# Layer-1 cross attention: the query block folded into the attention block

## The edit

`cross1_queries` is gone; its work stands in the attention Block. TensorE projects query tile 0, the own rows, then query tile 1, and goes on to the first main keys. The queries are turned after the projection of chunk 0. The own attention is spread over steps 1 to 3. The entry's weights lie in `stacks` slots that are not in use yet, other small tiles in `probs`, `halves` and `total`. ScalarE makes the high part of the queries from PSUM while VectorE makes the full value, and ScalarE issues four of the 12 query DMAs. The ones-rows of `stacks` are set slot by slot in steps 1 and 2.

```diff
-            turn_own()
+            project_queries(0)
+            project_own()
+            project_queries(1)
             for n in range(STEPS + 1):            # TensorE
...
                     turn_keys(n - 1)
+                if n == 3:
+                    own_values()
                 for i in range(2, 8):
...
                         keys_values(n, (0, 5, 10, 15, 20, 24)[i - 2], (5, 10, 15, 20, 24, 28)[i - 2])
+                    if n == 1 and i == 3:
+                        own_scores()
+                if n == 0:
+                    turn_queries()
+                    turn_own_keys()
+                if n == 2:
+                    turn_own_probs()
+                if n == 3:
+                    turn_own()
...
+            act.wait_ge(own_loaded, 64)           # ScalarE
+            for a in range(3):
+                entry_rstds(a)
             for n in range(STEPS + 1):
+                if n == 3:
+                    copy_own_probs()
...
+                if n == 1:
+                    place_queries()
+                    own_exps()
                 if n < N:
                     squares_of_keys(n)
                     copy_values(n)
+                    if n == 0:
+                        queries_high(1)
                     keys_rstd(n)
+                    if n == 0:
+                        queries_high(0)
+                        own_keys()
+                if n == 3:
+                    copy_own()
...
-            split_queries()
+            context_rows()                        # VectorE
             for part in range(WEIGHT_PARTS):
                 prepare_weights(0, part)
+            dve.wait_ge(own_loaded, 64)
+            dve.wait_ge(q_projected, 1)
+            heads_normed(0, ps[:, SCORE, :], 0, q_normed)
+            dve.wait_ge(own_projected, 1)
+            heads_normed(1, ps[:, OUT, :], 2, own_k_normed)
+            dve.wait_ge(q_projected, 2)
+            heads_normed(2, ps[:, SCORE + 1, :], 1, q_normed)
+            own_values_masked()
             for n in range(STEPS + 3):
...
+                    if n == 3 and k in (4, 5):
+                        own_biased(k - 4)
...
+                if n == 1:
+                    own_softmax()
                 if n < N:
                     variances(n)
+                if n == 0:
+                    queries_full(0)
...
                 if n < N:
                     keys_normed(n)
+                if n == 0:
+                    queries_full(1)
+                    queries_low()
+                    own_keys_masked()
...
-            sp.wait_ge(q_split, 2)
-            for j in range(HG):
-                heads = queries[:].rearrange("p (g j) s -> p j g s", j=HG)[:, j].bitcast(F32)
-                rows = slice(j * HD, (j + 1) * HD)
-                for place, part in enumerate((q_high, q_high, qT)):
-                    sp.dma_start(heads[place * HD:(place + 1) * HD], part[rows]).then_inc(q_landed, 16)
+            for place, part, made_by in ((0, q_high, high_made), (2, q_low, low_made)):
+                sp.wait_ge(made_by, QT if place == 0 else 1)
+                for j in range(HG):
+                    sp.dma_start(place_of_head(place, j), part[j * HD:(j + 1) * HD]).then_inc(q_landed, 16)
...
-            pool.wait_ge(w_ready, 1)
-            nc.gpsimd.memset(stacks[STACK:SHIFTED, :, :, :].bitcast(F32), 1.0).then_inc(prepared, 1)
-            pool.wait_ge(prepared, 1)
+                if n in (1, 2):                   # GpSimd, in its loop over the steps
+                    pool.wait_ge(klo_done, n)
+                    for slot in (2 * n - 2, 2 * n - 1):
+                        at_least(pool, prepared, slot)
+                        nc.gpsimd.memset(stacks[STACK:SHIFTED, slot].bitcast(F32), 1.0).then_inc(prepared, 1)
+                    pool.wait_ge(prepared, 2 * n)
```

More of the change, by code:

```diff
@@ L101, in layernorm_transposed @@
         logvar, rstd = t.sb("logvar", [P, QT]), t.sb("rstd", [P, QT])
-        xn = t.sb("xn", [P, QT, HID])
+        if xn is None:
+            xn = t.sb("xn", [P, QT, HID])
         turned = t.psum("turned", [P, QT, HID])
@@ L1311, in closes, with cross_attention_1 @@
         return 0 <= p < self.chunks and p % SPAN == SPAN - 1
-def cross1_attention(nc, T, c, probs, qT, q_high, own, attnT, ctxT_hi, ctxT_lo, load_next):
+def cross_attention_1(nc, T, c, ctxT_hi, ctxT_lo, output, load_next):
     GW = 2 * HG * HD
@@ L1334, in cross1_attention @@
         t = Tiles(nc, ctx, "cross1", c["finished"])
+        attnT = output.attnT
+        probs = t.sb("probs", [P, SLOTS, CH])
         w_raw = t.sb("w_raw", [P, CC, GW])
@@ L1342, in cross1_attention @@
         w_mean, b_mean = t.sb("w_mean", [P, CC * HG]), t.sb("b_mean", [2, HG])
-        stacks = t.sb("stacks", [P, STACKS, HG, CH], F32R)
+        with ExitStack() as early:
+            stacks = Tiles(nc, early, "cross1").sb("stacks", [P, STACKS, HG, CH], F32R)
+        entry_w = t.sb("entry_w", [P, STACKS, HG * CH])
         queries = t.sb("queries", [P, H, S], F32R)
@@ L1356, in cross1_attention, with load_entry @@
         total = t.sb("total", [P, 2, S])
+        qT, q_high, xnT = (probs[:, at:at + 2, :].rearrange("p a (b s) -> p (a b) s", s=S) for at in (0, 2, 6))
+        own, q_low = probs[:, 4:6, :], xnT
+        bq, bv, own_v = probs[0:1, 8, :], probs[:, 9, :], probs[:, 10, :].rearrange("p (a n) -> p a n", a=2)
+        mask_v = probs[:, 11, 0:S].rearrange("p (b w) -> p b w", w=HD)
+        yT = probs[:, 11, S:2 * S].rearrange("p (k r t) -> p k r t", k=CC, t=DCA)
+        xn = halves[:, 0:2, :]
+        centered, squared = halves[:, 0:3, :], halves[:, 3:6, :]
+        own_probs, own_probsT = halves[:, 6, :], halves[:, 7, :]
+        own_kT = total[:, 0, :].rearrange("p (g w) -> p g w", g=NG)
+        mask_k = total[:, 1, 0:HG * DCA].rearrange("p (j w) -> p j w", w=DCA)
+        NQ = HID // HD
+        means, sums_sq, logs, rstds = (factor[:, 0, at * 3 * NQ:(at + 1) * 3 * NQ].rearrange("p (a g) -> p a g", g=NQ)
+                                       for at in range(4))
+        best = factor[:, 1, 0:QT * H]
+        wd, bd = entry_w[:, 1].rearrange("p (k n) -> p k n", k=CC), entry_w[0:1, 3, 0:2 * HID]
+        wq = entry_w[:, 2].rearrange("p (k n) -> p k n", k=HC)
+        affine_q = t.sb("affine_q", [P, 4])
+        q_loaded, own_loaded = t.sem("q_loaded"), t.sem("own_loaded")
+        def load_entry(sp):
+            sp.dma_start(wq, T["wq1"].rearrange("(k p) n -> p k n", p=P)).then_inc(q_loaded, 16)
+            sp.dma_start(bq, T["bq1"]).then_inc(q_loaded, 16)
+            sp.dma_start(wd, T["wkv_dca"].rearrange("(k p) n -> p k n", p=P)).then_inc(own_loaded, 16)
+            sp.dma_start(bd, T["bkv_dca"]).then_inc(own_loaded, 16)
+            sp.dma_start(affine_q[:], T["affine1"]).then_inc(own_loaded, 16)
+            sp.dma_start(bv, T["bv1"].to_broadcast([P, HID])).then_inc(own_loaded, 16)
+        layernorm_transposed(nc, c, "norm3", c["x"], xnT, load_entry, xn)
         ps = t.psum("ps", [P, 8, CH])
@@ L1366, in cross1_attention @@
             t.sem, ("w_loaded", "const_loaded", "prepared", "w_ready", "bias_rows_ready", "chain_w"))
-        q_split, q_landed, own_turned, own_copied = map(t.sem, ("q_split", "q_landed", "own_turned", "own_copied"))
+        masks_made, mask_k_steps, mask_v_steps, y_made, entry_chain = map(
+            t.sem, ("masks_made", "mask_k_steps", "mask_v_steps", "y_made", "entry_chain"))
+        q_projected, own_projected, entry_sums, entry_log, entry_rstd = map(
+            t.sem, ("q_projected", "own_projected", "entry_sums", "entry_log", "entry_rstd"))
+        q_normed, q_turned, q_made, high_made, low_made, q_landed = map(
+            t.sem, ("q_normed", "q_turned", "q_made", "high_made", "low_made", "q_landed"))
+        own_k_normed, own_k_turned, own_k_scaled, own_k_masked, own_v_made = map(
+            t.sem, ("own_k_normed", "own_k_turned", "own_k_scaled", "own_k_masked", "own_v_made"))
+        own_scored, own_shifted, own_exped, own_normed, own_p_turned, own_p_copied, own_done, own_made, own_turned, \
+            own_copied = map(t.sem, ("own_scored", "own_shifted", "own_exped", "own_normed", "own_p_turned",
+                                     "own_p_copied", "own_done", "own_made", "own_turned", "own_copied"))
         kv_done, sq_done, v_done, var_done, log_done, rstd_done, kn_done = map(
@@ L1399, in width, with place_of_head @@
             return min(CH, MAIN - p % NCH * CH)
+        def place_of_head(place, j):
+            heads = queries[:].rearrange("p (g j) s -> p j g s", j=HG)[:, j].bitcast(F32)
+            return heads[place * HD:(place + 1) * HD]
         def first_of_span(m):
@@ L1485, in turn_own @@
                 for q in range(QT):
+                    pe.wait_ge(own_made, q + 1)
                     for k in range(HC):
@@ L1489, in turn_own, with project_queries @@
                 last.then_inc(own_turned, 1)
+            def project_queries(q):
+                if q == 0:
```

(150 more changed lines are left out.)

184 lines of the change are left out of this document (5 added, 179 removed).

## The computation

```python
y_dca, y_main = y[:, -16:, :], y[:, :-16, :]
kv_dca = (y_dca @ Wkv_dca + bkv_dca).reshape(b, 16, 2, H, HD)
k_dca, v_dca = _ln(kv_dca[:, :, 0], kn_dca_w, kn_dca_b), kv_dca[:, :, 1]
q = _ln((x @ Wq + bq).reshape(b, s1, H, HD), qn_w, qn_b)        # layernorm per head
kv = ...  # y_main @ Wk + bk, y_main @ Wv + bv
k, v = _ln(kv[..., :HD], kn_w, kn_b), kv[..., HD:]
ctx = _attn(q, k, v) + _attn(q, k_dca, v_dca)                   # two softmaxes, added
return ctx @ Wo + bo
```

## The kernel as it stood

| What | Value |
|---|---|
| median of three runs | 1940.53 us |
| profiled execution, its own time | 1943.73 us |
| its span in the trace | 1942.0 us |
| TensorE matmul (PE) busy | 1722.9 us (89%) |
| VectorE (DVE) busy | 1100.7 us (57%) |
| ScalarE (ACT) busy | 1113.1 us (57%) |
| GpSimd (POOL) busy | 285.6 us (15%) |
| mean granted TensorE clock | 0.921 of full speed |

### Profiler output for the unedited kernel

The page is one execution under the profiler, slowest core; times in us unless marked ns, Lnnn a source line. Parts: engine busy times, 40 slices in busy tenths (PEclk is TensorE's granted clock), DMA queues, the critical chain, the costliest instruction groups (busy, mean ns, idle before and its releaser), DMA issues. The chain is left out here.

```text
span 1942.0 us, 32379 instructions
## 1 busy us (share of the span) xinstructions
PE 1722.9 (89%) x10530; PEld 1340.0 (69%) x10530; DVE 1100.7 (57%) x2642; ACT 1113.1 (57%) x2300; POOL 285.6 (15%) x203
## 2 busy tenths in 40 slices
PE   7689999999999999999998999468999999885554
PEld 6478888888888888888866746257777777543222
DVE  3456655555666555556522511547777767438966
ACT  5367777777777777777732401025666666517622
POOL 2000000000000000000000000024555555501900
PEclk9799999999999999999998989769999999985567
DMA  7000000000000000000062040132222222630000
GB/s 273 3 6 7 3 5 5 3 5 5 5 3 5 5 3 5 5 5 1 4 227 90 24 184 1 49 74 67 73 67 72 66 68 69 225 114 1 2 1 11
DMA packets 53762, 89.41 MB, mean 46 GB/s; under 512 B 9489, under 2 KB 19225, under 8 KB 52514
## 3 DMA queue, kind: packets, MB, share of 16 engines
q1 hardware_dynamic: 53666, 88.17, 14.6%
HBM read 60.88 MB, written 0.52 MB: 32 GB/s over the span
## 5 line engine op out<-in xcount | busy, mean ns | idle before, releaser
L488 PE MATMUL cross_pc_ps<-layer_ctx_hl,cross_pt_hi 128*128 128x512 f32 x1024 | 371.3, 402 | 1.9 <-DVE cross_pt_lo L640 1.8
L640 DVE TENSOR_TENSOR cross_pt_lo<-cross_t_ps,cross_pt_hi 128x512 fp32r<-128x512 f32 x256 | 165.6, 686 | 333.1 <-ACT cross_pt_hi L583 333.1
L490 PE MATMUL cross_pc_ps<-layer_ctx_hl,cross_pt_lo 128*128 128x256 f32 x1024 | 287.0, 280 | 0.0
L488 PEld LDWEIGHTS cross_pc_ps<-layer_ctx_hl,cross_pt_hi 128*128 128x128 f32 x1024 | 192.4, 188 | 47.7 <-ACT cross_pt_hi L583 2.5
L1777 DVE TENSOR_REDUCE cross_chunk_max<-cross_ps 128x1 f32<-128x512 f32 (+1 forms) x256 | 171.8, 684 | 83.1 <-PE cross_ps L1524 81.3
L490 PEld LDWEIGHTS cross_pc_ps<-layer_ctx_hl,cross_pt_lo 128*128 128x128 f32 x1024 | 193.3, 189 | 3.7
L1650 ACT ACTIVATE layer1cross_probs<-cross_ps 128x512 f32<-128x512 f32 x256 | 145.4, 596 | 83.8 <-PE cross_ps L1554 77.3
L571 ACT ACTIVATE cross_probs<-cross_probs,cross_negmax 128x512 f32<-128x512 f32 x256 | 183.7, 732 | 2.3 <-DVE cross_negmax L662 2.3
L550 ACT ACTIVATE cross_sq_hi<-cross_k_ps 128x512 fp32r<-128x512 f32 x128 | 76.5, 598 | 174.4 <-PE cross_k_ps L447 174.4
L651 DVE CUSTOM_DVE_ANT_0 cross_probs<-cross_s_ps,cross_rrms 128x512 f32<-128x512 f32 x256 | 166.0, 684 | 17.4 <-ACT cross_rrms L563 11.8
L1461 POOL TENSOR_TENSOR cross_halves<-layer1cross_probs 128x512 f32<-128x512 f32 x120 | 152.9, 1302 | 11.4 <-ACT layer1cross_probs L1650 11.4
(11 more groups left out here) (362 smaller groups left out, 3628.1 us busy)
## 6 DMA issues: line engine op xcount, KB each, us to landing
cross_stacks<-cross_k_hi SPq DMA_DIRECT2D x256, 64.0 KB, 2.0
cross_stacks<-cross_k_lo SPq DMA_DIRECT2D x128, 64.0 KB, 2.0
queries_wq<-in_wq SPq DMA_DIRECT2D x4, 1024.0 KB, 9.0
queries_raw<-in_ctxT SPq DMA_DIRECT2D x4, 1024.0 KB, 8.1
queries_raw<-in_ctx SPq DMA_DIRECT2D x4, 1024.0 KB, 5.8
layer_rows_w<-in_wo SPq DMA_DIRECT2D x4, 1024.0 KB, 8.4
layer_wide_w<-in_wq_s SPq DMA_DIRECT2D x4, 1024.0 KB, 13.0
layer_rows_w<-in_wo_s SPq DMA_DIRECT2D x1, 4096.0 KB
```

The lines of the kernel that those rows point to most:

```text
L488: nc.tensor.matmul(pc_ps[:, q, :], pt_hi[:, q, cols], ctx_hl[:, tile, :], start=(tile == 0), stop=False)
L490: last = nc.tensor.matmul(pc_ps[:, q, 0:CD], pt_lo[:, q, cols], ctx_hl[:, tile, 0:CD], start=False, stop=(tile == NT - 1))
L640: nc.vector.tensor_tensor(pt_lo[:, q, :], t_ps[:, q, :], pt_hi[:, q, :].bitcast(F32), ALU.subtract).then_inc(ptlo_done, 1)
```

## Expected

It took the chunk walk as TensorE-bound behind a chain of waits. Keys 37 us earlier, less a longer stretch to the row maxima (14 us against 9.4) and 5 us for own work, left 27.5 us off: 1913 us, range 1905 to 1923.

## On the chip

The edit saved 1.0% of the run time.

The kernel takes 1921.90 us after the change (median of four runs, 1918.92 to 1924.99) against 1941.84 us before (also four runs, one more than in the median of 1940.53): a ratio of 0.9897, 95% interval 0.9871 to 0.9923, or 19.9 us less. The profiled execution took 1922.92 us. The median lies inside the forecast range, but 9 us above the likeliest value.

The account below looks back on a forecast made before the run.

Parts of the forecast that it names:

- the forecast range: Whole kernel: 1905 to 1923 us after the change.
- the likeliest value: Whole kernel: 1913 us after the change.
- time taken out of the entry's chain comes off the end: Waits ahead of the long chunk walk delay everything behind them, so shortening them shortens the kernel; faster by over 0.3%: chance 0.94.
- the first scores: End of the pipeline's filling: first scores start near 1297 us in the trace instead of 1324.5.
- first keys 37 us earlier: Stage entry: keys follow the projections directly, weights prepared under them, ready at about 1253 us instead of 1290.
- from the first keys to the first row maxima: Filling: 14 us instead of 9.4, for query work and query DMAs that no longer run ahead of the keys.
- what the own attention costs in its new place: From first row maxima to first scores: 5 us on top of the 24.9 us of before.
- mostly they fill gaps: Filling steps: own scores, softmax, transposes and values mostly fit into idle time, but are given 5 us.
- The feared case: Own attention and query DMAs stay serial, the 27.8 us are paid again in the filling, about 1950 us; slower: chance 0.03.
- the steady walk follows unchanged: Long TensorE-bound walk over the chunks behind the first scores: same work, so the time won ahead of it is kept.
- 27.5 us: Time by which the first scores come earlier, 1297 instead of 1324.5 us, expected off the end.

## Afterwards

### Why the prediction was right, and where it was not

**The main cause.** The kernel is 19.9 us faster because the chain of waits ahead of the first key chunk is shorter; the walk over the 32 chunks behind it runs at the same pace (310.1 us from chunk 5 to chunk 31, before and after). The keys of chunk 5, by which the filling of the pipeline is over, come 24.1 us earlier, measured from the start of the stage; call this the lead. Undoing the change in steps splits it. With the whole attention of the 16 own context rows put back ahead of the first chunk, but in the single Block, the kernel took 1928.0 us and the lead was 17.3 us. With the first weights' preparation put back behind it as well it took 1936.6 us and the lead was 10.7. So 6.8 us of lead come from running the own attention between chunks, 6.6 from preparing the weights under the projections, and the 10.7 that remain from the leaner entry in one Block. What is in that remainder (no meeting of the engines between Blocks, fewer VectorE passes, query copies made while the own attention runs) was not taken apart. By median times, each against the kernel before that ran beside it, the parts are 7.4, 7.9 and 4.6 us; these hold the spread of the tail's clock, told below, as well.

**Right: direction, and the first scores.** The prediction said that time taken out of the entry's chain comes off the end, and forecast the first scores (they start in step 4, the last of the filling) at 1297 us in the trace; they came at 1297.8. That they agree so closely is in part luck: the first keys came 1.4 us earlier than forecast, the stretch from them to the first row maxima was 3.2 us longer, and the one from there to the first scores 0.9 us shorter. Two of its readings are slightly off and change nothing: there are four projections in the entry, not five, and from their end to 1276.5 it is 27.9 us, not 27.8.

**Right in size, incomplete in reason: first keys 37 us earlier.** They were (the high part of chunk 0's keys: 31.07 us after the stage's start instead of 68.25). The prediction credited this to keys that follow the projections directly, ahead of the own attention, and named the early weights without a price. With the own attention ahead of the keys again they still came 15.2 us earlier than before: 6.4 because the weights lay ready, 8.8 because the entry was shorter. That part would have been there without any interleaving.

**Too small: from the first keys to the first row maxima.** Estimated at 14 us, it took 17.2 (1251.6 to 1268.8). The prediction named the query copies, and the trace has them in this stretch: the first key copies stand behind them on the same queue, and TensorE waited 7.3 us for the key copies. No run put the key copies first, so what that order costs is not shown. What it missed is that the weight load of the second head group (group 1) is issued between the two, and that VectorE meets it, in program order, ahead of the own softmax and the second chunk's keys. VectorE waited 8.2 us there. With that load moved ahead of the query copies the stretch took 16.15 us and TensorE still waited 5.4 us for the key copies, but the second chunk's keys followed sooner: the lead grew by 3.7 us and the kernel took 1918.2 us.

**About right: what the own attention costs in its new place.** The steps from the first row maxima to the first scores were given the 24.9 us of before plus 5 for the own attention; they took 29.0, and 23.8 with the own attention left out, so 5.2 is its price there. Over the whole head of the stage it costs more: leaving it out altogether was worth 24.5 us of lead in the kernel before (1917.9 us) and 12.1 in the kernel after (1904.6 us). The change hides about half of it, not nearly all as "mostly they fill gaps" suggests; 4.9 of the 12.1 come ahead of the first keys, where its projection stands as before. The feared case, an own attention as serial as before and an end at 1950 us, did not come.

**The step that failed: "the steady walk follows unchanged".** The prediction carried its 27.5 us from the first scores straight to the end. The profiles show 26.7 us there and 20.8 us between the spans, and most of the 5.9 us between the two is TensorE's granted clock, for which the prediction had no term. About 2 us went in step 4, the step of the first scores and still part of the filling; 1.4 of them in a stretch where the same 90 matmuls ran at 0.85 of full clock instead of 1.00 (12.74 us instead of 11.37). Another 2.9 us went in the tail, from the last chunk's keys to the last exponential, with the same work at 0.82 instead of 0.94. And 1.0 us went behind the stage (249.80 against 248.78 us from the last exponential to the end). The walk itself was unchanged; its two ends were not. The tail's length followed its clock in the profiles of all seven kernels: 31.99 us at 1.00, 33.6 at 0.94 to 0.95, 34.5 at 0.89, 36.4 at 0.82. The work in it is the same. What lies behind the stage went with it: 249.70 to 249.80 us in the three kernels whose tail ran at 0.82, 248.58 to 248.93 in the other four. The Trainium skill, page "TensorE: Matmul & The Clock Gate", section "Part 1: The HAM clock gate (the "warmup" mystery)", says that the clock follows how busy TensorE has recently been and that the count of slow matmuls at the start of one kernel varies from run to run. The traces agree in that the same tail ran at different clocks in different kernels; that it varies between runs of one kernel no trace here shows, as each kernel has one profile. Whether the change makes the lower clock in step 4 and in the tail more likely, or the profiles happened to fall so, stays open.

### What to carry to other kernels

When a block is pulled forward, follow not only its own chain but what it then meets: the next loads in the same DMA queue and the next instructions in the consuming engine's program. Price a merge of stages by its parts; small preparations that move under matmuls (here 4.3 us of VectorE steps, worth 6.6 us of lead) can pay as much as the interleaving one looks at (6.8). And a lead won at the head of a long loop is not yet the gain at the end: here the clock at the loop's two ends took most of 5.9 us from it, and with the own attention left out of the kernel after, the tail gave 1.6 us on top (31.99 us instead of 33.57).

### What was not expected of the hardware

A pause in TensorE's work was paid for twice. With the own attention ahead of the first chunk and the weights prepared late, TensorE waited 3.65 us and then took 5.6 us for the first chunk's projection (mean granted clock 0.59), which takes 3.5 us with the weights ready; in the kernel before the same projection took 6.3 us (1283.9 to 1290.2) at a granted clock of 0.50, that is 1.2 GHz. With the weights ready the stretch ran at 1.00, 2.4 GHz.

The tail of the stage shows a spread of 4.4 us (31.99 to 36.43) between kernels whose work there is the same. It goes with TensorE's granted clock (1.00 to 0.82), and TensorE's busy time there grows by as much (27.24 to 31.88 us). That is as large as the effect of single edits here, so a difference of a few microseconds was read from the lead inside the stage and not from the whole time.
